# A state-space token loop with paired evictions, fewer small VectorE instructions and another placement of the transposed tiles

**Profiler page.** How to read it: one execution, slowest core, us unless ns; L and a number is a source line. 1 busy time by engine, 2 the same in 40 slices (tenths; PEclk the granted TensorE clock), 3 DMA queues, 4 the chain that set the end, 5 groups by cost and what they waited for, 6 DMA issues and landing times.

```text
span 1589.4 us, 36041 instructions
## 1 busy us (share of the span) xinstructions
PE 1339.7 (84%) x11547; PEld 1119.8 (70%) x11547; DVE 1045.4 (66%) x2678; ACT 864.3 (54%) x1580; POOL 705.3 (44%) x825
## 2 busy tenths in 40 slices
PE   3892477878888888888885689999997999999996
PEld 3882255666666766666665467787786999999996
DVE  3663367888888888888886458865443555555553
ACT  1211347576766666776664445455553655556553
POOL 0000154566666766666663005520003655566553
PEclk9996689999999999999997799999998999999998
DMA  9773032431121222211123232233332222322231
GB/s 219 203 212 112 8 101 73 122 110 63 67 74 59 74 74 74 74 62 65 59 96 95 79 96 79 88 96 96 99 97 71 82 84 84 89 77 89 87 90 29
DMA packets 111913, 143.40 MB, mean 90 GB/s; under 512 B 12641, under 2 KB 91038, under 8 KB 111671
## 3 DMA queue, kind: packets, MB, share of 16 engines
q1 hardware_dynamic: 96936, 109.69, 22.8%
q0 software_dynamic: 11920, 29.76, 6.4%
q10 hardware_dynamic: 2944, 2.42, 0.7%
HBM read 95.16 MB, written 48.39 MB: 90 GB/s over the span
## 4 chain that ended last, share of the span: by engine, by line
PE 53%; DVE 12%; ACT 10%; issue 8%; DMA 4%; POOL 1%; SPq 0%; ACTq 0%; POOLq 0%; DVEq 0%
PE ps L1778 9%; PE ps L1729 8%; PE ps L1596 7%; PE ps L1618 5%; PE ps L1798 3%; PE ps L1800 3%; PE ps L1799 3%; PE ps L1742 2%; PE ps L1744 2%; PE ps L1743 2%; DMA arena<-ffn_rows,arena 2%; DVE arena L1197 2%; DVE arena L527 2%; DVE arena L1182 2%; PE ps L1600 2%
## 5 line engine op out<-in xcount | busy, mean ns | idle before, releaser
L1503 DVE SCALAR_TENSOR_TENSOR arena<-arena,g_scale 128x512 f16<-128x512 f32 x159 | 119.2, 750 | 135.4 <-ACT arena L1012 135.4
L1009 ACT ACTIVATE arena<-ps,inv_h 128x512 f32<-128x512 f32 x159 | 107.3, 675 | 157.8 <-PE ps L1778 157.8
L819 POOL DMA_INDIRECT arena<-ffn_rows,arena x106 | 109.0, 1029 | 187.1 <-issue 186.8
L1778 PE MATMUL ps<-arena,w_all 128*128 128x256 f16 x1590 | 185.2, 274 | 2.6 <-DVE arena L1513 2.6
L1464 DVE SCALAR_TENSOR_TENSOR arena<-arena,g_scale 128x768 f16<-128x768 f32 (+1 forms) x90 | 97.0, 1090 | 116.0 <-ACT arena L999 116.0
L1729 PE MATMUL ps<-arena,w_all 128*128 128x384 f16 (+1 forms) x900 | 158.9, 330 | 16.6 <-DMA arena<-n_cols 16.5
L1778 PEld LDWEIGHTS ps<-arena,w_all 128*128 x1590 | 154.5, 98 | 22.8 <-issue 3.0
L827 POOL DMA_INDIRECT out_dram<-arena x106 | 107.5, 1014 | 127.8 <-DVE arena L1519 109.6
L1618 PEld LDWEIGHTS ps<-arena 128*128 128x128 f32 x1080 | 131.3, 195 | 46.3 <-DVE arena L527 26.8
L1618 PE MATMUL ps<-arena 128*128 128x64 f32 x1080 | 138.4, 279 | 27.1 <-DVE arena L527 27.1
L996 ACT ACTIVATE arena<-ps,inv_h 128x768 f32<-128x768 f32 (+1 forms) x90 | 80.0, 889 | 147.8 <-PE ps L1729 147.8
(11 more groups left out here) (274 smaller groups left out, 3514.5 us busy)
## 6 DMA issues: line engine op xcount, KB each, us to landing
ffn_rows<-arena SPq DMA_DIRECT2D x30, 577.5 KB, 3.3
arena<-in_txt_dram SPq DMA_DIRECT2D x128, 96.0 KB
arena<-in_L_ffn_W_dram SPq DMA_DIRECT2D x18, 576.0 KB, 6.2
w_all<-in_x_dram SPq DMA_DIRECT2D x16, 588.0 KB
n_cols<-arena SPq DMA_DIRECT2D x30, 288.0 KB, 3.1
arena<-n_cols SPq DMA_DIRECT2D x30, 288.0 KB, 3.1
arena<-ffn_rows SPq DMA_DIRECT2D x29, 289.5 KB, 2.9
ffn_rows<-arena SPq DMA_DIRECT2D x29, 289.5 KB, 2.6
```

What stands on the lines that cost most here:

```text
L1503: dve.scalar_tensor_tensor(g_lo[t.par][:, cs, :], g32[i].rearrange("p (c t) -> p c t", c=2), g_scale[:, 0:1], g_hi[t.par][:, cs, :], ALU.m ...
L1778: last = nc.tensor.matmul(o, W[0:n, bass.ds(e, 1), c * P:(c + 1) * P], r, start=m == 0, stop=m == 4)
```

**Starting point.**

| | before |
|---|---|
| time, median of 3 runs | 1597.42 us (1591.13 to 1597.76) |
| the profiled execution: time, span | 1591.47 us, 1589.4 us |
| busy in the span: TensorE matmul / weight load | 1339.7 us (84%) / 1119.8 us (70%) |
| VectorE / ScalarE / GpSimd | 1045.4 us (66%) / 864.3 us (54%) / 705.3 us (44%) |
| granted TensorE clock, mean | 0.945 |
| first and last start of the decay matmul (token loop) | 193.8 and 843.1 us |

**Computes.**

```python
h = concatenate([patches @ W.T + b, txt], axis=1)        # 16 x 708 x 192
def step(h, x_t):                                         # per time, x_t = layernorm(h) at that time
    zxbcdt = x_t @ W_in                                   # 192 -> 902
    z, xBC, dt = split(zxbcdt)
    xBC = silu(xBC * w_last + conv_b); x, Bm, Cm = split(xBC)
    dt = softplus(dt + dt_bias); dA = exp(dt * A)
    h = h * dA + (dt * x) * Bm
    y = einsum('bhpn,bn->bhp', h, Cm) + D * x
    y = y * silu(z)
    y = y * rsqrt(mean(y * y) + EPS) * norm_w
    return h, y @ W_out
h = h + scan(step, layernorm(h))
p, routes = max and argmax of softmax(layernorm(h) @ Ws + bs)   # 9 experts
h = h + where(routes == 0, common, p * sel + (1 - p) * common)  # experts 192 -> 768 -> 192 with gelu
```

**Change tried.** The z and x tiles of a group lie side by side, as do B and C, so that one ScalarE tanh and one VectorE gate handle a pair of PSUM banks (eight instructions of each become four). The scaling of dt, its absolute value and its positive part move from VectorE to ScalarE. The router forms the largest probability as the reciprocal of the sum of exponentials, and finds the expert from the logits instead of the probabilities, with five chained instructions instead of eight. VectorE's decay product and M stand ahead of the gates of the second tile. ScalarE takes the decay's exponential ahead of the copies of the transposed rows. The layer-norm statistics of the group two steps ahead are interleaved with the chain of dt at the end of the step, instead of those of the next group at its start. The addition and the gate of a y tile are two functions, and for the last tile they are set apart. The transposes of y use banks 4, 5 and 6.

```diff
-        zs = [k3(ar.take(GT * D_INNER), D_INNER) for _ in range(2)]
-        xs = [k3(ar.take(GT * D_INNER), D_INNER) for _ in range(2)]
-        Bs = [ar.take(GT * P, D_STATE) for _ in range(2)]
-        Cs = [ar.take(GT * P, D_STATE) for _ in range(2)]
+        zx = [ar.take(2 * GT * D_INNER).rearrange("p (k a c) -> p k a c", k=GT, a=2) for _ in range(2)]
+        zs, xs = [[b[:, :, a] for b in zx] for a in range(2)]
+        BC = [ar.take(2 * GT * P, D_STATE).rearrange("p (a t) -> p a t", a=2) for _ in range(2)]
+        Bs, Cs = [[b[:, a] for b in BC] for a in range(2)]
...
-        T2_BANK = (2, 3, 4)
+        T2_BANK = (4, 5, 6)
...
@@ ScalarE
-                        act.activation(zs[par][:, q, :], ps[:, b, 0:384], ACT.Tanh, scale=inv_in[:, 0:1])
-                        act.activation(xs[par][:, q, :], ps[:, b + 1, 0:384], ACT.Tanh, scale=inv_in[:, 0:1]).then_inc(th_done, 1)
+                        act.activation(dtv[:, q * HEADS:(q + 1) * HEADS], ps[:, b + 1, 384:390], ACT.Identity, scale=inv_in[:, 0:1])
+                        act.activation(zx[par][:, q], ps[:, b:b + 2, 0:384], ACT.Tanh, scale=inv_in[:, 0:1]).then_inc(th_done, 1)
...
                 tanh(0)
+                if valid(prv):
+                    at_least(act, L_mm, prv.n + 1)
+                    at_least(act, M_v, prv.n)
+                    at_least(act, M_g, 2 * prv.n)
+                    act.activation(decay, ps[:, 6, 0:GT * HEADS * TIMES], ACT.Exp).then_inc(E_done, 1)
                 if valid(p3):
...
                     move_split(nAC, nD, nE, t3_ev)
-                if valid(prv):
-                    at_least(act, L_mm, prv.n + 1)
-                    at_least(act, M_v, prv.n)
-                    at_least(act, M_g, 2 * prv.n)
-                    act.activation(decay, ps[:, 6, 0:GT * HEADS * TIMES], ACT.Exp).then_inc(E_done, 1)
                 tanh(1)
...
                 if valid(group):
-                    at_least(act, dt_c, DT_LINKS * group.n + 1)
-                    act.activation(u_, nabs, ACT.Exp).then_inc(u_done, 1)
+                    at_least(act, dec_in_done, group.n)
+                    at_least(act, th_done, 4 * group.n + 3)
+                    act.activation(relu, dtv, ACT.Relu)
+                    act.activation(nabs, dtv, ACT.Abs).then_inc(abs_done, 1)
+                    at_least(act, abs_done, group.n + 1)
+                    act.activation(u_, nabs, ACT.Exp, scale=-1.0).then_inc(u_done, 1)
...
@@ VectorE
-                        dve.tensor_scalar(dtv[:, q * HEADS:(q + 1) * HEADS], ps[:, b + 1, 384:390], inv_in[:, 0:1], None, ALU.mult)
-                        dve.scalar_tensor_tensor(zs[par][:, q, :], zs[par][:, q, :], 1.0, ps[:, b, 0:384], ALU.add, ALU.mult)
-                        dve.scalar_tensor_tensor(xs[par][:, q, :], xs[par][:, q, :], 1.0, ps[:, b + 1, 0:384], ALU.add, ALU.mult).then_inc(silu_done, 1)
...
+                    n = P if q < 3 else D_STATE
+                    dst = zx[par][:, q] if q < 3 else BC[par]
+                    dve.scalar_tensor_tensor(dst, dst, 1.0, ps[0:n, b:b + 2, 0:384], ALU.add, ALU.mult).then_inc(silu_done, 1)
...
                 silu(0)
-                if valid(nxt):
+                if isinstance(group.n, int) and group.n == -1:
                     c1 = Chain(dve, ln1_c, nxt.n, 6)
                     at_least(dve, ld_h[nxt.par], 16 * GT * (nxt.j + 1))
-                    at_least(dve, ln1_p, 4 * nxt.n)
                     statistics(c1, st1, mv1, h_in[nxt.par])
-                silu(1)
                 if valid(prv):
                     at_least(dve, E_done, prv.n + 1)
...
                     form_M(dve, 0).then_inc(M_v, 1)
+                silu(1)
...
                 silu(2)
-                if valid(group):
-                    at_least(dve, silu_done, 4 * group.n + 3)
-                    cd.step(dve.scalar_tensor_tensor(nabs, dtv, -1.0, dtv, ALU.mult, ALU.min))
-                y_tile(1)
+                y_first(1)
+                y_second(1)
                 silu(3)
-                y_tile(2)
...
+                for k in range(GT):
+                    if dt_on:
+                        cd.sync()
+                        cd.step(dve.scalar_tensor_tensor(ser, ser, 1.0 / (2 * (LOG1P_TERMS - k) - 5), w_, ALU.add, ALU.mult))
+                    if ln_on:
+                        c1.step(dve.bn_stats(st1[:, 6 * k:6 * k + 6], h_in[after.par][:, k]))
...
@@ TensorE
                     if q == 0:
                         at_least(pe, t1_ev, 3 * (group.n + 1))
-                        at_least(pe, t2_ev, 3 * (group.n - 1) - 1)
...
                     if valid(pp):
-                        at_least(pe, y1_done, 3 * pp.n + 2)
+                        at_least(pe, t2_ev, 3 * (pp.n + 1))
                     nc.tensor.matmul(ps[:, 6, 0:GT * HEADS * TIMES], later[:, :], decay_in, start=True, stop=True).then_inc(L_mm, 1)
...
-                        at_least(pe, silu_done, 4 * group.n + (3 if k < 2 else 4) if valid(group) else 4 * group.n)
+                        at_least(pe, silu_done, 4 * (group.n + 1) if valid(group) else 4 * group.n)
```

More of the change, by code:

```diff
@@ L150, in build_kernel @@
         minus_half = sb("minus_half", [P, 4])
-        iota9p9 = sb("iota9p9", [P, EXPERTS])
+        from_last = sb("from_last", [P, EXPERTS])
         tok_b_bc = sb("tok_b_bc", [P, D])
@@ L266, in build_kernel @@
         dtv, nabs, u_, den, rec, s_, w_, ser, relu, dts, a_ = [ar.take(SH) for _ in range(11)]
-        lmax, rsum, rrec, pmax = [ar.take(GT) for _ in range(4)]
-        ld_, le_, pr_, eq_, cand = [ar.take(GT * EXPERTS) for _ in range(5)]
+        lmax, rsum, rrec = [ar.take(GT) for _ in range(3)]
+        ld_, le_, cand = [ar.take(GT * EXPERTS) for _ in range(3)]
         co = Area()
@@ L358, in build_kernel @@
         dt_c = sem("dt_c")
+        abs_done = sem("abs_done")
         u_done = sem("u_done")
@@ L440, in build_kernel @@
         SC_ROUTER, SC_ALL = 18, 29
-        DT_LINKS = 9 + LOG1P_TERMS - 1
+        DT_LINKS = 7 + LOG1P_TERMS - 1
         RT_COUNT, RT_SLOT = 16, 35
-        SM_LINKS = 8
+        SM_LINKS = 5
         WP_BANKS = ((0, 5), (5, 5), (10, 4))
-        T2_BANK = (2, 3, 4)
+        T2_BANK = (4, 5, 6)
         Y_BANK = (7, 6, 7)
@@ L724, in _ @@
                                pattern=blocks, channel_multiplier=1).then_inc(prep_g, 1)
-            pool.iota(iota9p9[:, :], [[1, EXPERTS]], base=9, channel_multiplier=0,
+            pool.iota(from_last[:, :], [[1, EXPERTS]], base=-EXPERTS, channel_multiplier=0,
                       allow_small_or_imprecise_dtypes=True).then_inc(prep_g, 1)
@@ L900, in tanh @@
                     if q < 3:
-                        act.activation(zs[par][:, q, :], ps[:, b, 0:384], ACT.Tanh, scale=inv_in[:, 0:1])
-                        act.activation(xs[par][:, q, :], ps[:, b + 1, 0:384], ACT.Tanh, scale=inv_in[:, 0:1]).then_inc(th_done, 1)
-                    else:
-                        act.activation(Bs[par], ps[0:D_STATE, b, 0:384], ACT.Tanh, scale=inv_in[0:D_STATE, 0:1])
-                        act.activation(Cs[par], ps[0:D_STATE, b + 1, 0:384], ACT.Tanh, scale=inv_in[0:D_STATE, 0:1]).then_inc(th_done, 1)
+                        act.activation(dtv[:, q * HEADS:(q + 1) * HEADS], ps[:, b + 1, 384:390], ACT.Identity, scale=inv_in[:, 0:1])
+                        act.activation(zx[par][:, q], ps[:, b:b + 2, 0:384], ACT.Tanh, scale=inv_in[:, 0:1]).then_inc(th_done, 1)
+                    else:
+                        act.activation(BC[par], ps[0:D_STATE, b:b + 2, 0:384], ACT.Tanh, scale=inv_in[0:D_STATE, 0:1]).then_inc(th_done, 1)
                 def square(k):
@@ L1175, in silu, with y_first @@
                     b = pair(q)
[L1176 to L1179, removed]
-                        dve.tensor_scalar(dtv[:, q * HEADS:(q + 1) * HEADS], ps[:, b + 1, 384:390], inv_in[:, 0:1], None, ALU.mult)
-                        dve.scalar_tensor_tensor(zs[par][:, q, :], zs[par][:, q, :], 1.0, ps[:, b, 0:384], ALU.add, ALU.mult)
-                        dve.scalar_tensor_tensor(xs[par][:, q, :], xs[par][:, q, :], 1.0, ps[:, b + 1, 0:384], ALU.add, ALU.mult).then_inc(silu_done, 1)
[L1183 to L1187, removed]
+                    n = P if q < 3 else D_STATE
+                    dst = zx[par][:, q] if q < 3 else BC[par]
+                    dve.scalar_tensor_tensor(dst, dst, 1.0, ps[0:n, b:b + 2, 0:384], ALU.add, ALU.mult).then_inc(silu_done, 1)
+                def y_first(k):
                     if not valid(prv):
@@ L1195, in y_tile, with y_second @@
                     dve.tensor_tensor(y[:, k, :], ps[:, Y_BANK[k], 0:384], xD[:, k, :], ALU.add).then_inc(y1_done, 1)
+                def y_second(k):
+                    if not valid(prv):
+                        return
                     at_least(dve, y1_done, 3 * prv.n + k + 1)
@@ L1239, in step @@
                                                  rows[pp.par][:, k, D:2 * D], ALU.mult, ALU.add).then_inc(h2_done, 1)
-                y_tile(0)
```

(80 more changed lines are left out.)

**After the run.** New time over old: 0.9872, so faster.

The changed kernel takes 1575.88 us (median of 4 runs, 1573.77 to 1579.18) against 1597.59 us for the kernel before beside it: a ratio of 0.9872, 95% interval 0.9837 to 0.9906. That is 21.7 us less, half of the 45 us that were forecast.

The account below looks back on a forecast made before the run. TensorE and VectorE were both taken as nearly full, with TensorE's idle 26 of 200 us to be won. Gains of 1.3 and 0.4 less 0.2 give 1.5 us times 30 groups, 45 us: 1552 us, range 1528 to 1586.

Parts of the forecast that it names:

- 1.3 us a group from the other banks: Next group's first projection: transposes of y leaving banks 2 and 3 win 1.3 of its 1.8 us wait.
- M, 0.4 us a group: First y product on TensorE: bringing M forward removes its wait for M, 0.4 us a group.
- 11.7 us of VectorE's idle time: VectorE, 400 to 600 us: idles 11.7 us for a gate, and M is brought forward ahead of that gate.
- New waits, 0.2 us a group: Steady loop: 0.2 us a group taken off the 1.7 us gain for waits that the change adds.
- The early groups may gain less: First groups, which also split weights: may gain less than the 1.5 us a group; no size given.
- Nothing for VectorE's shorter work: VectorE gets about 2 us a group shorter, which only keeps it from becoming the limit; nothing added.
- The strongest way to the other side: Last y tile's copy delays decay, M, first y product: 2 us late per group gives about 1612 us; slower 0.08.

**Why the prediction was right in direction and wrong in size.**

**The main cause.** The change is faster because VectorE forms the decay product and M (the masked matrix of the recurrence) earlier. With that part undone the kernel took 1602.9 us instead of 1575.9; with that part alone added to the kernel before, 1582.5 instead of 1595.2. The steady loop hides this gain: parts undone one at a time in the changed kernel show that M's place saves 1.27 us a group there, while two other parts cost nearly as much, the later copies of the transposed rows 0.82 us and the layer-norm statistics at their new place 0.31 us. So a group took 21.3 us before and after, and what is left of the gain lies ahead of that loop. And the gain is only half of the forecast because the wait that was to give most, the projection's wait for the copies of y, gave nothing: with the transposes of y put back in banks 2, 3 and 4 the kernel took 1572.9 us.

**The step that failed: 1.3 us a group from the other banks, 39 of the 45 us.** The prediction took the transposes of y out of the banks that the next projection needs, and counted 1.3 us of that projection's 1.9 us wait as gained. The wait was read rightly (16.9 us in nine waits, 400 to 600 us) and no copy of y ends it any more; 0.76 us is left, for the copies of the normalized input. But its price was taken from its own length. A second branch starts at the same input transposes and ends at row transposes that TensorE does soon after the projection: ScalarE's copies, its normalized rows and their rounding, and 1.6 us of GpSimd, 6.1 us in all. TensorE got to the row transposes earlier and waited there for 1.4 us instead of 0.4 to 0.5, so 0.9 of the 1.1 us came back. Two runs show that this branch held the loop: 1.76 us of idle work on GpSimd in it made the changed kernel take 1627.6 us, and ScalarE's normalized rows taken earlier made it take 1536.6 us. In that order the banks are worth 12 to 20 us: 1548.6 us without them. Alone in the kernel before they cost 22 us (1614.5 against 1592.0 us). The largest wait that came with them there is 0.94 us a group, the transposes of y waiting in banks 4 and 5 for the gate of C, a wait that the prediction did not look for.

**M, 0.4 us a group: right in its total, in part by luck.** M alone gained 12.8 us, 0.43 us for each of 30 groups, but only 0.21 us a group in the steady loop for which the term was worked out; most of the rest came in the start and the first groups. The prediction did not see that the part undone would cost 27 us in the changed kernel. It also read 11.7 us of VectorE's idle time as standing ahead of the one gate that M passes; they are 25 waits ahead of the gates of all three token tiles, 0.4 to 0.8 us a group at the second.

**New waits, 0.2 us a group: too small.** Taking the decay's exponential ahead of the copies of the transposed rows made the router wait 0.46 us for these copies. With the copies first again the kernel took 1558.1 us, 17.8 us less, and a group of the steady loop 0.82 us less; in 400 to 600 us no wait for M was left without that move. That is more than the router's wait; part of it is clock: in 400 to 600 us the mean granted clock was 1.00 in that run and 0.98 in the changed kernel.

**"The early groups may gain less": the reverse.** In the profiled executions all that was saved was saved before group 7: 8.0 us up to the first decay matmul and 9.7 us in groups 0 to 7. The 8 us come from the layer-norm statistics, formed earlier: with them put back the first decay matmul is at 193.6 us again, and with them alone in the kernel before it is at 184.9 us. These starts are of single executions and not steady to better than some us (189.6 us in the run with the copies of the transposed rows put back, which keeps the early statistics; 188.5 us with M alone, which does not have them). But the statistics lengthen the steady period (21.31 against 21.00 us), a cost for which the prediction's sum has no term, and as a whole they are worth little: 1578.6 us without them, and 7 us slower when added alone to the kernel before. Of the 9.7 us, M alone gave 4.3 and the statistics alone 3.2 (172.6 and 173.7 us for that stretch, from 176.9); no run tells where the other 2 us lie.

**Nothing for VectorE's shorter work: right.** VectorE shed 21 of 173 us in the steady window and the period did not change. Splitting the pairs again left 1575.7 us, and giving VectorE the small instructions back left 1570.5 us. The Trainium skill, page Perfetto Trace Analysis, section Optimizing Scalar/DVE Operations, says that grouping into larger operations can improve throughput if the engine is saturated; the traces agree with the condition: VectorE, busy for 87% of 400 to 600 us before and for 76% after, was not what held the loop.

**The strongest way to the other side** was the copy of the last y tile standing ahead of the decay matmul in one chain. It did not come: in the whole loop of the changed kernel the decay matmul and its weight load were held up once, for 0.2 us; the kernel before has 3.8 us there, for VectorE.

The sum over the changed kernel is then: M earlier saves 27 us, the later row copies cost 18 us, and banks, pairs, small instructions and statistics are each within 6 us of nothing (each undone by itself, by medians). These single effects do not add up to the 21.7 us exactly, since each depends on which wait ends last beside it.

**What to carry to other kernels.**

In a software pipeline whose engines all wait for each other, a wait on the busiest engine is not worth its length: follow what starts at the same event, and see which later wait the engine will reach sooner. If a parallel branch ends within the length of the wait, shorten both; here the order of a few instructions on ScalarE, which no engine's busy time points to, was worth 39 us, and the bank change alone cost 22. When a buffer moves to other banks, list the readers of the new banks as well as those of the old ones. Undo each part of a bundled change by itself: this one carried a part that saves 27 us and one that costs 18 us, and without the second it runs in 1558.1 us.

**What the runs showed of the hardware.**

A wait that the profile calls "issue" can be a wait for GpSimd: in the group looked at in each of the two kernels the row transposes started 0.1 us after GpSimd's last low part, and 1.76 us of idle powers ahead of these low parts lengthened that wait from 1.4 to 3.0 us a group.

The granted clock of TensorE fell to half in single stretches inside the steady loop, with no idle time of TensorE longer than 1.9 us in the 20 us ahead. Busy time of TensorE and granted clock, kernel before:

```profile
492.00:494.00 2.00, 0.57 (x2) 0.87 0.00 0
494.00:496.00 2.00, 2.00 (x8) 0.50 0.00 0
496.00:498.00 2.00, 2.00 (x12) 0.78 0.80 296
498.00:500.00 2.00, 2.00 (x18) 1.00 0.00 0
```

The same in the kernel after:

```profile
542.00:544.00 2.00, 0.54 (x7) 1.00 0.33 121
544.00:546.00 2.00, 2.00 (x15) 0.75 0.17 49
546.00:548.00 2.00, 2.00 (x8) 0.50 0.40 103
548.00:550.00 2.00, 2.00 (x26) 0.90 0.50 143
```

0.50 is 1.2 GHz, 1.00 is 2.4 GHz. Each time TensorE had just waited, for the copies of y before and for the low parts after, as it does in every group; the fall came in one group of four, and that group took 21.9 to 22.1 us where the others took 21.0 to 21.2. In the run with the normalized rows early, and in the one with the row copies first, the mean clock of 400 to 600 us is 1.00. It is 1.00 as well with the early statistics alone in the kernel before, where a group took 22.25 us, so a full clock by itself does not make the loop short. That the loops before and after agree to 0.01 us over four groups, with different waits in them, is a coincidence as far as the runs show: single parts undone in the changed kernel moved a group by -0.8 to +1.3 us.
